# Recommendation tower: table loads cut at row 112, vectors stored slot by slot, two more tables looked up by product, and a new order of TensorE's work

### What does this kernel compute?

```python
e = jnp.stack([tbl_f[ids[:, f]] for f in range(26)], axis=1)   # written out in the reference
combined = jnp.concatenate([dense[:, None, :], e], axis=1)      # 512 x 27 x 128
inter = jnp.einsum('bfd,bgd->bfg', combined, combined)[:, IU0, IU1]   # upper triangle, 351 values
h = jnp.concatenate([dense, inter, dense], axis=1)              # 512 x 607
h = jnp.maximum(h @ W_top1 + b_top1, 0.0)                       # 607 x 512
h = jnp.maximum(h @ W_top2 + b_top2, 0.0)                       # 512 x 256
y = h @ W_top3                                                  # 256 x 1
```

### What does the change do?

- Each whole-table load is issued as two DMAs, rows of partitions 0 to 111 and 112 to 124; the ids are broadcast to 128 partitions instead of 125.
- Twelve tables instead of ten are looked up by product: ten of 1000 rows for all four tiles, and two of 1250 rows (10 row groups) for tiles 2 and 3. 14 tables are gathered for every tile, and two more for tiles 0 and 1: 60 gathers instead of 68.
- The vectors are stored slot by slot (`vecs[D, NV, B]`) instead of example by example. Copies out of PSUM write contiguously; a gram reads 27 elements that lie 2 KB apart. The dense vectors are loaded straight into slot 0, which takes away a VectorE copy.
- The one-hot matrices lie in a ring of 15 slots instead of two sets of eight.
- All turns of tiles 0 and 1 are done early, and TensorE's order behind the first ten tables is written out anew, with grams put between the products of the late tables and between the products of layers 1 and 2. All twelve tables are split and compared on ScalarE in one run of the early loop; on VectorE the second late table stands behind the first grid.
- The weights are issued between tables 5 and 8 instead of behind table 8.

The diff, cut to its core:

```diff
-    EARLY = 8
-    LATE = ((2, 0), (2, 1))
-    ROWS = 1000
+    WHOLE = 10
+    LATE = 2
+    LATE_TILE = 2
+    ROWS = (1000, 1250)
     def __init__(self, table_rows, tiles):
-        small = [f for f, rows in enumerate(table_rows) if rows == self.ROWS]
-        self.by_product = small[:self.EARLY + len(self.LATE)]
-        self.first = [0] * self.EARLY + [first for first, _ in self.LATE]
-        assert len(self.by_product) == len(self.first)
-        assert [p for _, p in self.LATE] == sorted(p for _, p in self.LATE)
+        small = [f for rows in self.ROWS for f, r in enumerate(table_rows) if r == rows]
+        self.by_product = small[:self.WHOLE + self.LATE]
+        self.first = [0] * self.WHOLE + [self.LATE_TILE] * self.LATE
+        self.k_tiles = [table_rows[f] // KR for f in self.by_product]
...
-    ahead = [item for tile in turns for item in tile][:NB[0] + EXTRA_TURNS]
+    ahead = turns[0] + turns[1]
     for n in range(NE):
         early.append(("lookup", n))
-        if n >= 1 and ahead:
+        if n >= 2 and ahead:
             early.append(ahead.pop(0))
     early += ahead
...
+    order = early + [("lookup", LA), turns[2][0], ("lookup", LB)] + pairs_of(0) + turns[2][1:2] + pairs_of(1) \
+        + turns[2][2:] + turns[3][:1] + pairs_of(2) + turns[3][1:] + pairs_of(3)
...
-        ids_p = sb("ids_p", [KR, RING, B], I32)
-        raw = sb("raw", [KR, RING, KT * D])
-        high = sb("high", [KR, RING, KT * D], F32R)
-        low = sb("low", [KR, RING, KT * D], F32R)
-        onehot = sb("onehot", [KR, 2 * KT, B], F32R)
-        row_int = sb("row_int", [P, KT], I32)
-        row_no = sb("row_no", [P, KT])
-        minus_row_no = sb("minus_row_no", [P, KT])
+        ids_p = sb("ids_p", [P, RING, B], I32)
+        raw = sb("raw", [KR, RING, KMAX * D])
+        high = sb("high", [KR, RING, KMAX * D], F32R)
+        low = sb("low", [KR, RING, KMAX * D], F32R)
+        onehot = sb("onehot", [KR, HOT_SLOTS, B], F32R)
+        row_int = sb("row_int", [P, 2, KMAX], I32)
+        row_no = sb("row_no", [P, 2, KMAX])
+        minus_row_no = sb("minus_row_no", [P, 2, KMAX])
         distance = sb("distance", [KR, B])
         ident = sb("ident", [P, P])
         rows = sb("rows", [P, row_at[NT], D])
-        dense = sb("dense", [D, B])
-        vecs = sb("vecs", [D, B, NV])
+        vecs = sb("vecs", [D, NV, B])
...
+        def wait_for_slot(engine, g):
+            n, count = used(g)
+            if g == hot_at[n + 1] - 1:
+                engine.wait_ge(bank_full, looked_up(n))
+            else:
+                engine.wait_ge(hot_used, count)
...
                 sp.dma_start(ids_p[:, n % RING, :],
-                             product_ids[n:n + 1, :].to_broadcast([KR, B])).then_inc(ids_p_in[n], 16)
-                rows_of = tables[plan.by_product[n]].rearrange("(p k) d -> p k d", k=KT)
+                             product_ids[n:n + 1, :].to_broadcast([P, B])).then_inc(ids_p_in[n], 16)
+                rows_of = tables[plan.by_product[n]].rearrange("(p k) d -> p k d", k=KT[n])
                 for x, ks in enumerate(pieces(n)):
-                    sp.dma_start(raw[:, n % RING, ks.start * D:ks.stop * D].rearrange("p (k d) -> p k d", d=D),
-                                 rows_of[:, ks.start:ks.stop, :]).then_inc(table_in[n][x], 16)
-            def load_weights():
-                sp.dma_start(wp[:, :, :], w_pairs).then_inc(wp_in, 16)
-                sp.dma_start(w2[:, :, :], W_top2.rearrange("(c p) n -> p c n", p=P)).then_inc(small_in, 16)
-                sp.dma_start(w3[:, :], w3_cols).then_inc(small_in, 16)
-                sp.dma_start(b1[:, :], b1_cols).then_inc(small_in, 16)
-                sp.dma_start(b2[:, :], b2_cols).then_inc(small_in, 16)
+                    for ps_ in (slice(0, WIDE), slice(WIDE, KR)):
+                        sp.dma_start(raw[ps_, n % RING, ks.start * D:ks.stop * D].rearrange("p (k d) -> p k d", d=D),
+                                     rows_of[ps_, ks.start:ks.stop, :]).then_inc(table_in[n][x], 16)
...
-            for n in range(NE):
+            for n in range(5):
                 table(n)
-            sp.dma_start(dense[:, :], dense_t).then_inc(dense_in, 16)
+            sp.dma_start(vecs[:, 0, :], dense_t).then_inc(dense_in, 16)
             sp.dma_start(wd_ab[:, 0, :], W_top1[0:D, :]).then_inc(wd_in, 16)
             sp.dma_start(wd_ab[:, 1, :], W_top1[W_top1.shape[0] - D:, :]).then_inc(wd_in, 16)
-            load_weights()
-            for n in range(NE, NP):
+            for n in range(5, 8):
+                table(n)
+            sp.dma_start(wp[:, :, :], w_pairs).then_inc(wp_in, 16)
+            sp.dma_start(w2[:, :, :], W_top2.rearrange("(c p) n -> p c n", p=P)).then_inc(small_in, 16)
+            sp.dma_start(w3[:, :], w3_cols).then_inc(small_in, 16)
+            sp.dma_start(b1[:, :], b1_cols).then_inc(small_in, 16)
+            sp.dma_start(b2[:, :], b2_cols).then_inc(small_in, 16)
+            for n in range(8, NP):
                 table(n)
             sp.wait_ge(y_ready, NT)
...
-                    dst, src = vecs[:, first:B, plan.slot[item[1]]], bank[m][:, first:B]
+                    dst, src = vecs[:, plan.slot[item[1]], first:B], bank[m][:, first:B]
...
-                if item[0] == "lookup" and item[1] + 2 < NE:
+                if item[0] == "lookup" and item[1] + 2 < NP:
...
             def compare(n, k):
-                if n >= 2:
-                    dve.wait_ge(hot_used, (n - 2) * KV + k + 1)
+                g = hot_at[n] + k
+                if g >= HOT_SLOTS:
+                    wait_for_slot(dve, g - HOT_SLOTS)
                 first = P * plan.first[n]
-                dve.tensor_scalar(onehot[:, (n % 2) * KT + k, first:B], ids_p[:, n % RING, first:B],
-                                  row_no[0:KR, k:k + 1], None, ALU.is_equal).then_inc(onehot_dve, 1)
+                dve.tensor_scalar(onehot[:, g % HOT_SLOTS, first:B], ids_p[0:KR, n % RING, first:B],
+                                  row_numbers(n, k), None, ALU.is_equal).then_inc(onehot_dve, 1)
...
+            prepare(LA)
+            make_grid(0)
+            prepare(LB)
+            make_grid(1)
+            relu1(0)
+            relu1(1)
+            copy_y(0)
+            make_grid(2)
+            copy_y(1)
+            relu1(2)
+            copy_y(2)
+            make_grid(3)
+            relu1(3)
+            copy_y(3)
...
+            def begin_gram(t):
+                gram_next[0], gram_next[1] = t, 0
+                pe.wait_ge(bank_copied, vectors(t))
+                if t == 0:
+                    pe.wait_ge(dense_in, 16)
+                    pe.wait_ge(gram_zeroed, 1)
+                else:
+                    pe.wait_ge(grid_turned, t)
+            def grams(n):
+                t = gram_next[0]
+                for x in range(gram_next[1], min(gram_next[1] + n, P)):
+                    c, i = x // 4, x % 4
+                    b = t * P + QUAD * i + c
+                    col = (c % HALF) * NV
+                    last = pe.matmul(gram[QUAD * i:QUAD * i + NV, c // HALF, col:col + NV],
+                                     vecs[:, :, b], vecs[:, :, b], start=True, stop=True)
+                    if x == P - 1:
+                        last.then_inc(gram_ready, 1)
+                gram_next[1] += n
...
                         pe.matmul(dst[:, cols], high[:, n % RING, k * D:(k + 1) * D], hot, start=(k == 0), stop=False)
+                        grams(beside)
                         if k in starts:
                             pe.wait_ge(low_ready, done + starts.index(k) + 1)
                         last = pe.matmul(dst[:, cols], low[:, n % RING, k * D:(k + 1) * D], hot, start=False,
-                                         stop=(k == KT - 1))
-                        if k < KV:
+                                         stop=(k == KT[n] - 1))
+                        if k < KT[n] - 1:
                             last.then_inc(hot_used, 1)
+                            grams(beside)
...
+            begin_gram(0)
+            fill_bank(("lookup", LA), beside=6)
+            grams(P)
+            layer1_dense(0)
+            fill_bank(turns[2][0])
+            begin_gram(1)
+            fill_bank(("lookup", LB), beside=6)
+            grams(P)
+            for item in pairs_of(0):
+                fill_bank(item)
+            layer1_pairs(0)
+            fill_bank(turns[2][1])
+            layer1_dense(1)
+            for item in pairs_of(1):
+                fill_bank(item)
+            layer2(0)
+            for item in turns[2][2:]:
+                fill_bank(item)
+            begin_gram(2)
+            layer1_pairs(1, beside=6)
+            layer3(0)
+            layer1_dense(2)
+            layer2(1, beside=7)
+            grams(P)
+            fill_bank(turns[3][0])
+            layer3(1)
+            for item in pairs_of(2):
+                fill_bank(item)
+            layer1_pairs(2)
+            for item in turns[3][1:-1]:
```

(174 more changed lines are left out.)

101 lines of the change are left out of this document (35 added, 66 removed).

### Where does the old version spend its time?

How to read it: one execution, slowest core, us unless ns; L and a number is a source line. 1 busy time by engine, 2 the same in 40 slices (tenths; PEclk the granted TensorE clock), 3 DMA queues, 4 the chain that set the end, 5 groups by cost and what they waited for, 6 DMA issues and landing times.

```text
span 138.2 us, 3441 instructions
## 1 busy us (share of the span) xinstructions
PE 100.8 (73%) x1504; PEld 84.4 (61%) x1504; DVE 52.6 (38%) x114; ACT 58.6 (42%) x85; POOL 72.6 (53%) x75
## 2 busy tenths in 40 slices
PE   5976239993989295671876808984999749974994
PEld 5954127671757173450754708973999649964992
DVE  3246056555565460822911192370501005100511
ACT  3015081909393842905832534640073602860222
POOL 4787777878787877878877787774000000000000
PEclk9999965999599959999599995999599999999999
DMA  1764444444444698944444542212000000000000
GB/s 46 105 169 160 167 169 154 168 154 171 157 166 152 202 241 229 216 153 159 134 159 158 171 154 71 58 38 62 5 0 0 5 5 0 5 5 0 5 5 1
DMA packets 6589, 14.43 MB, mean 104 GB/s; under 512 B 1847, under 2 KB 2359, under 8 KB 6574
## 3 DMA queue, kind: packets, MB, share of 16 engines
q1 hardware_dynamic: 4398, 9.75, 20.8%
q0 software_dynamic: 2176, 4.46, 13.2%
HBM read 14.20 MB, written 0.00 MB: 103 GB/s over the span
## 4 chain that ended last, share of the span: by engine, by line
PE 32%; DMA 30%; SPq 15%; DVE 9%; ACT 6%; issue 6%; DVEq 0%; ACTq 0%
DMA raw<-tbl 30%; SPq L283 7%; PE gram L560 6%; PE topC L607 5%; ACT vecs L366 4%; DVE onehot L426 4%; PE topA L590 3%; PE topB L590 3%; DVE low L442 2%; PE turned L544 2%; PE topC L529 2%; ACT high L326 2%; PE topC L526 2%; SPq L290 2%; PE topA L585 2%
## 5 line engine op out<-in xcount | busy, mean ns | idle before, releaser
L312 POOL DMA_INDIRECT rows<-tbl,ids_g x68 | 71.9, 1057 | 21.7 <-issue 20.4
L426 DVE TENSOR_SCALAR onehot<-ids_p,row_no 125x512 fp32r<-125x512 int32 (+1 forms) x70 | 27.5, 459 | 7.2 <-DMA ids_p<-product_ids 7.2
L326 ACT ACTIVATE high<-raw 125x1024 fp32r<-125x1024 f32 (+1 forms) x11 | 10.8, 980 | 38.4 <-DMA raw<-tbl 38.4
L366 ACT ACTIVATE vecs<-turned 128x512 f32<-128x512 f32 (+3 forms) x23 | 23.9, 1103 | 6.7 <-PE turned L529 5.2
L526 PE MATMUL turned<-onehot,high 125*128 125x512 f32 (+1 forms) x48 | 19.4, 416 | 9.3 <-ACT high L326 8.2
L442 DVE TENSOR_TENSOR low<-raw,high 125x1024 fp32r<-125x1024 f32 (+1 forms) x11 | 12.4, 1131 | 35.5 <-ACT high L326 32.7
L560 PE MATMUL gram<-vecs 128*27 128x27 f32 x1024 | 13.2, 195 | 10.5 <-issue 6.8
L529 PE MATMUL turned<-onehot,low 125*128 125x512 f32 (+1 forms) x48 | 19.2, 413 | 2.2 <-DVE low L442 2.2
L560 PEld LDWEIGHTS gram<-vecs 128*27 128x27 f32 x1024 | 11.2, 105 | 12.7 <-issue 8.5
L526 PEld LDWEIGHTS turned<-onehot,high 125*128 125x128 f32 x48 | 10.5, 219 | 12.5 <-issue 9.0
L366 ACT ACTIVATE pairs<-turned 117x128 f32<-117x128 f32 (+1 forms) x8 | 2.9, 360 | 26.6 <-PE turned L537 26.6
(11 more groups left out here) (53 smaller groups left out, 111.5 us busy)
## 6 DMA issues: line engine op xcount, KB each, us to landing
raw<-tbl SPq DMA_DIRECT2D x9, 500.0 KB
ids_p<-product_ids SPq DMA_DIRECT2D x10, 250.0 KB
rows<-tbl,ids_g POOLq DMA_INDIRECT x68, 4.0
wp<-w_pairs SPq DMA_DIRECT2D x1, 702.0 KB
wd_ab<-W_top SPq DMA_DIRECT2D x2, 256.0 KB, 11.9
w<-W_top SPq DMA_DIRECT2D x1, 512.0 KB, 11.2
raw<-tbl SPq DMA_DIRECT2D x2, 250.0 KB
dense<-dense_t SPq DMA_DIRECT2D x1, 256.0 KB, 20.4
```

Source lines behind the costliest of these rows:

```text
L312: pool.indirect_dma_start(rows[:, at, :], None, tables[plan.gathered[t][s]], bass.IndirectOffsetOnAxis(ap=ids_g[:, at:at + 1], axis=0),).t ...
L326: act.activation(high[:, n % RING, cols], raw[:, n % RING, cols], ACT.Copy).then_inc(high_ready, 1)
L366: act.activation(dst, src, ACT.Copy).then_inc(bank_copied, 1)
L426: dve.tensor_scalar(onehot[:, (n % 2) * KT + k, first:B], ids_p[:, n % RING, first:B], row_no[0:KR, k:k + 1], None, ALU.is_equal).then_inc ...
```

### How fast was the old version?

| what | value |
|---|---|
| measured time, median of 3 | 138.64 us |
| the profiled execution's own time, its span | 138.2 us |
| TensorE busy | 100.8 us (73%) |
| VectorE busy | 52.6 us (38%) |
| ScalarE busy | 58.6 us (42%) |
| GpSimd busy, 68 gathers | 72.6 us (53%), the last slices of it near 95 us |
| DMA share of the chain that ended last | 30%, all of it table loads |
| from 20 to 30 us | TensorE busy 9.65 us, granted clock 0.76, DMA engines 0.44 busy, 161 GB/s |
| from 100 to 130 us | granted clock 1.00, DMA engines 0.01 busy |

### What was expected?

Table loads bound the kernel before 80 us; once cut, work per table would. Tables to 60 us, plus 56.4 + 4.8 + 4 + 3 - 8, gave 120 us; predicted 118, 8 times in 10 between 110 and 126.

### Faster or slower?

Slower: a run takes 15.4% more time than it did.

The changed kernel took 159.56 us (median of 4 runs, 158.3 to 161.03) against 139.03 us for the kernel before: a ratio of 1.154, 95% interval 1.138 to 1.171. The forecast was 118 us, with a range of 110 to 126.

The account below looks back on a forecast made before the run.

Parts of the forecast that it names:

- interleaving takes away about 7 us of waits: TensorE: grams put between products fill its waits for copies and grids, saving about 7 us.
- the 60 of the sum: Early loop: ten tables at 4.9 to 5.3 us, after a start of about 8 us, end near 60 us.
- the sum of 120: Whole kernel: 60 + 56.4 + 4.8 + 4 + 3 - 8 = 120 us, with 118 called likeliest.
- an earlier gram 0: Start of gram 0: can be earlier than the last table suggests, so 118 us is likeliest instead of 120.
- 56.4 + 4.8 + 4 + 3 - 1: Rest from first grid 56.4, gram 0 4.8, second late table's compare 4, gram step 3; fewer gathered slots save 1 us.
- The 2 KB step of the gram's reads: Grams on TensorE: reading one element every 2 KB costs some 3 us in all.
- three times as dear: Grams, strongest way to a slower kernel: 2 KB step adds 4 x 9.6 = 38 us, about 156 us; slower by over 2%: 0.03.
- The copies out of PSUM: ScalarE, per table: the slot-major copy of 1.21 us should become about 0.65 us.
- The narrow loads: Table loads before 80 us: 125-row transfers seem to use few of 16 DMA engines; cutting into 112 and 13 spreads them.
- Then loading no longer sets the pace: Early loop after the cut: work per table comes next, VectorE 4.1 us, TensorE 3.7 at full clock, ScalarE about 3.

### Why was the prediction wrong?

**The main cause of the slowdown: grams put between full-width products.** The change issues 6 or 7 grams (27 columns of weights each) in each of 58 gaps between products with 128 columns. With every tile's grams in one run instead, and nothing else changed, the kernel takes 135.8 us and not 159.6: 23.8 us. At the full clock each gap costs 0.35 us beside the time of its work. Behind each of the two late lookups 14 grams are left over in a run, so TensorE goes over to grams 57 times more than with one run for each of the three tiles, and 57 x 0.35 is 20 us. The stretch with gram 2 shows this cost without the clock, which was 1.00 in both kernels: 18.8 us with 20 gaps, 13.0 with one run. The rest of the 23.8 us fits the clock: in some 17 gaps of the changed kernel, between 71 and 101 us, TensorE ran at its lower level, and a gap with its product took 0.97 instead of 0.77 us, 3 us in all. Before each fall TensorE had been busy without a break (8.00 of 8.00 us from 63 to 71 us, 6.78 of 6.80 from 84.4 to 91.2). But with 16 grams in a gap it was busy for 9.80 of 9.80 us in the first late lookup and kept the upper level, so why the clock fell stays open. That it makes up the rest is worked out from the traces, not run by itself.

**What a gap costs is the change between narrow and full width.** With 16 grams in a gap and 24 gaps, the kernel took 143.5 us, and each gap still cost 0.33 us. A single extra product with 27 columns of weights between two looked-up products (0.12 us apart without it) added 0.36 us, about 0.31 of it beside its own work; one with 128 columns added 0.22 us, which is what two full-width float32 instructions of layer 1 take. Grams among the float32 products of layer 1 cost the same as among the looked-up ones (float32r in the program, one instruction a product instead of two): 0.87 us from product to product, less 0.22 for the product and 0.30 for the grams, leaves 0.35. So the data type isn't it. The Trainium skill, TensorEngine Tiling (Array Packing), "Key Properties", says that going to another tiling mode drains TensorE. If narrow weights count as another mode, the measurements agree, with 0.31 to 0.35 us there and back. They don't show that they do, nor what happens inside the engine.

**The step that failed: "interleaving takes away about 7 us of waits".** It was booked as a gain because it fills waits for copies and grids, and its own cost was taken as nothing. It was -7 in the sum and +24 on the chip: an error of 31 us, of the 42 by which the forecast missed. No row of the kernel before has grams among full-width products, so the price does not stand in any row there, and the forecast put it at nothing without a reason. Of the other 11 us, about 3 are the first late lookup, which began at 63.0 us and not at the 60 of the sum, and 2 are what was taken off the sum of 120 for an earlier gram 0. Some 5 are the stretch from that lookup to the end of the span: without the gain of 7 the forecast has 67.2 us for it (56.4 + 4.8 + 4 + 3 - 1), and without interleaving it took 72.2 (133.5 - 61.3).

**The 2 KB step of the gram's reads** was put at 3 us, with "three times as dear" as the way to a slower kernel. The grams of a tile, in one run, went from about 4.9 to 6.4 us, 1.3 times; taking the step away as well changed the kernel without interleaving from 135.8 to 133.8 us, less than its runs scatter. Beside the interleaving the step costs more, 9.2 us by the medians (159.6 to 150.4) and 15.3 between the fastest runs. There its 0.23 us per six grams comes in each of 58 gaps, and no such pause as adjacent grams in one run meet (0.9 to 2.3 us a tile) makes up for it. The two costs therefore don't simply add: with adjacent elements interleaving takes 16.6 us (133.8 to 150.4), with the step 23.8. The total that was given for a slower kernel, 156 us, was near by chance; its mechanism was the wrong one. The Trainium skill, SBUF — State Buffer, on "cachelines", says that accesses that each go to a new 16-byte line pay a penalty; the gram's spacing of 0.025 instead of 0.0095 us per instruction agrees. The copies out of PSUM gained what was expected, 0.605 instead of 1.212 us, but ScalarE wasn't what the stretch waited for.

**The narrow loads, right and worth more than was seen.** The forecast took a 125-row load to run on few DMA engines. With only the loads cut at row 112, the old kernel takes 116.5 us instead of 140.1. The mean DMA busy share from 10 to 30 us goes from 0.46 to 0.96, and ScalarE's wait for tables between 8 us and gram 0 from 34.2 to 2.3 us. The Trainium skill, DMA: Bandwidth & Descriptors, section "Why a DMA increments its semaphore by 16 and not by 1", says that a transfer runs on the largest number of engines up to 16 that divides its outermost size; an estimate by this rule is 5 for 125 rows and 16 for 112. The rise of the share agrees with it; no run here shows the number of engines of one transfer.

**"Then loading no longer sets the pace" failed in part.** With twelve tables by product instead of ten, ten of them ahead of gram 0 instead of eight, the 16 DMA engines themselves were full: a busy share of about 1.0 from 10 to 50 us, and ScalarE still waited 15.7 us for tables. They were as full in the old kernel with its loads cut (0.96 and 1.01), where they had two tables less to bring before gram 0. Gram 0 began at 63.3 us (forecast: about 60), when the loads alone would have let it begin at 51.1. With both gram costs undone, the changed kernel's profiled execution is 13.6 us longer than the one with the loads alone (129.7 and 116.1 us), which is just the later start of gram 0 (64.8 and 51.1); by the medians it is 17.3 us. That the two more tables make this delay, and not the tiles 0 and 1 turned early, was not tried by itself. No run shows what the eight fewer gathers brought.

In sum, by medians: 140.1 us before, on the chip of that run; 23.6 less for the loads, 17.3 more for the rest of the change, 2.0 more for the step with the grams in one run, 23.8 more for the interleaving: 159.6 us. The last two would share their sum otherwise if the interleaving were put in first (16.6 and 9.2). The first term alone would have met the forecast of 118.

### What carries over to other kernels?

Work in TensorE's idle time isn't free when its width of weights differs from that of its neighbours: price each change of width (0.3 us for a pair here) before you spread small products among large ones, and keep narrow products in long runs. When a change bundles several ideas, price each stage without the others: a transfer of 125 rows cut into 112 and 13 was worth 24 us by itself, and the parts put on top of it took all of that and more. Once the DMA engines are full (a share of about 1.0 here), whole-table lookups may cost DMA time again, so the balance between lookups and gathers has to be looked at anew.

### What did the runs show of the hardware that had not been expected?

- A pair of changes between full-width and 27-column weights costs TensorE 0.31 to 0.35 us at the full clock, whether 2, 12 or 32 instructions stand in the gap. A full-width float32 extra in the same place makes it 0.34 us from product to product, a narrow one 0.48.
- Gram instructions on adjacent elements followed each other every 0.0095 us at best, and TensorE paused 0.9 to 2.3 us a tile; with a 2 KB step they came every 0.025 us with hardly a pause, so the grams of a tile took only 1.3 times as long.
- Twice the DMA busy share gave 1.5 times the rate: 0.46 and 161 GB/s before, 0.96 and 239 GB/s with the loads alone.
- With six grams in a gap the late lookups were granted a mean clock of 0.72 and 0.70, with parts at the lower level; with 16 in a gap, or all in a single run, 1.00. TensorE was counted as busy in nearly all of each, so the busy share doesn't tell them apart.
